# The mask bias of the turned scores: from an identity matmul to a copy into the bank

**Profiler page.** How to read it: one execution, slowest core, us unless ns; L and a number is a source line. 1 busy time by engine, 2 the same in 40 slices (tenths; PEclk the granted TensorE clock), 3 DMA queues, 4 the chain that set the end, 5 groups by cost and what they waited for, 6 DMA issues and landing times.

```text
span 760.9 us, 16594 instructions
## 1 busy us (share of the span) xinstructions
PE 682.2 (90%) x5328; PEld 563.5 (74%) x5328; DVE 421.1 (55%) x1323; ACT 438.7 (58%) x859; POOL 261.2 (34%) x289
## 2 busy tenths in 40 slices
PE   3689999999999999999999999999998988988882
PEld 2567787877778788888888787878787776776652
DVE  2267666666666653535354535444446686676723
ACT  2347767677676755555455646454546666566450
POOL 4636425342344433131314131313133354352111
PEclk9999999999999999999999999999999999999998
DMA  3555545546555442323232323232324544434011
GB/s 108 97 114 138 140 104 113 113 142 181 128 138 126 103 120 57 93 56 91 55 91 56 113 56 114 57 112 58 112 57 125 135 118 107 131 72 99 16 30 41
DMA packets 83427, 74.52 MB, mean 98 GB/s; under 512 B 16048, under 2 KB 82480, under 8 KB 83360
## 3 DMA queue, kind: packets, MB, share of 16 engines
q1 hardware_dynamic: 79968, 68.19, 36.9%
q10 hardware_dynamic: 2272, 2.95, 1.2%
q0 software_dynamic: 1120, 2.53, 1.2%
HBM read 28.69 MB, written 6.29 MB: 46 GB/s over the span
## 4 chain that ended last, share of the span: by engine, by line
PE 69%; issue 10%; DVE 6%; ACT 6%; POOL 5%; DMA 3%; SPq 0%; ACTq 0%; POOLq 0%; DVEq 0%
PE ps_a L419 12%; PE ps_s L462 10%; PE ps_o L519 10%; PE ps_t L504 8%; PE ps_d L585 7%; PE ps_d L574 7%; PE ps_d L548 4%; PE ps_t L500 3%; PE ps_d L531 3%; DVE ps_s L679 2%; ACT probs L870 2%; DVE qf L661 2%; ACT v_c L863 2%; PE ps_d L555 1%; PE ps_a L482 1%
## 5 line engine op out<-in xcount | busy, mean ns | idle before, releaser
L870 ACT ACTIVATE probs<-ps_t 128x512 f32<-128x512 f32 x384 | 229.5, 600 | 207.7 <-PE ps_t L504 204.8
L679 DVE CUSTOM_DVE_ANT_0 ps_s<-ps_s,bias 128x256 f32<-128x256 f32 x384 | 155.8, 448 | 158.0 <-PE ps_s L462 156.1
L673 DVE TENSOR_REDUCE mx<-ps_s 128x2 f32<-128x512 f32 x192 | 132.2, 689 | 94.3 <-PE ps_s L462 93.2
L504 PE MATMUL ps_t<-q_stack,k_first 100*128 100x256 f32 x384 | 113.6, 378 | 0.0
L462 PE MATMUL ps_s<-k_second,q_stack 96*128 96x256 f32 x384 | 91.9, 321 | 15.0 <-DVE mx L679 14.7
L519 PE MATMUL ps_o<-probs,v_c 128*32 128x256 f32 x1536 | 93.4, 384 | 0.7 <-ACT probs L870 0.7
L462 PE MATMUL ps_s<-k_first,q_stack 96*128 96x256 f32 x384 | 86.2, 307 | 4.6 <-ACT k_first L843 3.8
L968 POOL TENSOR_TENSOR q_parts<-qf,q_parts 128x512 fp32r<-128x512 f32 x24 | 30.6, 1276 | 167.2 <-ACT q_parts L836 167.1
L462 PEld LDWEIGHTS ps_s<-k_second,q_stack 96*128 96x128 f32 x384 | 60.8, 192 | 26.6 <-DVE mx L679 24.5
L504 PEld LDWEIGHTS ps_t<-q_stack,k_first 100*128 100x128 f32 x384 | 75.9, 198 | 5.0
L504 PE MATMUL ps_t<-q_stack,k_second 100*128 100x256 f32 x384 | 79.0, 287 | 0.6 <-ACT probs L870 0.6
(11 more groups left out here) (109 smaller groups left out, 1064.9 us busy)
## 6 DMA issues: line engine op xcount, KB each, us to landing
q_stack<-q_parts SPq DMA_DIRECT2D x144, 128.0 KB, 3.2
k_second<-k_parts SPq DMA_DIRECT2D x144, 128.0 KB, 3.4
x_wait<-res SPq DMA_DIRECT2D x16, 256.0 KB, 2.8
xq<-x_wait SPq DMA_DIRECT2D x16, 256.0 KB, 3.0
xkv<-in_ctx SPq DMA_DIRECT2D x16, 256.0 KB, 3.9
res<-x_wait SPq DMA_DIRECT2D x16, 256.0 KB, 2.7
raw<-in_mask SPq DMA_DIRECT2D x16, 256.0 KB, 4.1
xq<-in_x SPq DMA_DIRECT2D x16, 128.0 KB, 3.0
```

The lines of the kernel that those rows point to most:

```text
L504: last = mm(ps_t[slot % 2][:, k * TOKENS:(k + 1) * TOKENS], k_stack[0:MAX_ROWS, pair_of(slot), k * P:(k + 1) * P], q_stack[j][c.p][0:MAX_R ...
L673: nc.vector.tensor_reduce(mx[b.p][:, :, place[0], place[1], place[2]], ps_s[slot % 2][:].rearrange("p (t q) -> p t q", t=HALVES), AXIS.X, ...
L679: nc.vector.tensor_tensor_reduce(at, at, bias[b.p][:, q], 1.0, -HUGE, ALU.add, ALU.max, mx[b.p][:, q, place[0], place[1], place[2]:place[2 ...
L870: nc.scalar.activation(probs[:, block_of(slot), slot % BLOCK_SLOTS], ps_t[slot % 2][:], ACT.Exp, scale=SCALE).then_inc(exp_done, 1)
```

**Old kernel.**

| what | before |
|---|---|
| median of 3 runs | 768.33 us (764.03 to 773.35) |
| profiled execution | 762.77 us, span 760.9 us, granted clock 0.992 |
| TensorE busy | 682.2 us, 90% |
| VectorE busy | 421.1 us, 55% |
| ScalarE busy | 438.7 us, 58% |
| GpSimd busy | 261.2 us, 34% |
| chain that ended last | TensorE 69%, issue 10%, VectorE 6%, ScalarE 6%, GpSimd 5%, DMA 3% |
| TensorE, 60 to 260 us (mostly stage 0) | 190.75 of 200 us busy |
| TensorE, 260 to 500 us | 230.73 of 240 us busy |
| TensorE, 500 to 730 us | 209.80 of 230 us busy |

**Computes.**

```python
def mha(xq, xkv, mask):                       # three times, one per stage
    q, k, v = xq @ Wq + bq, xkv @ Wk + bk, xkv @ Wv + bv     # split into 16 heads
    scores = where(mask, q @ k.T / sqrt(16), -1e9)
    return softmax(scores) @ v @ Wo + bo

x = x + mha(x, x, mask0)                      # stage 0
x = x + mha(x, ctx, mask1)                    # stage 1, with the feed-forward layer
x = x + relu(x @ W1 + b1) @ W2 + b2
x = layernorm(mha(x, ctx, ctx, mask2) + x) * gamma + beta    # stage 2, no biases
```

**Modification.** The identity matmul goes. Before the matmuls of a slot with `second(slot)` false, the bias is copied into the slot's `ps_t` bank: by VectorE for the even bank (slots 0, 4, 8, 12, three slots ahead in VectorE's own order), by ScalarE for the odd bank (slots 1, 5, 9, 13). Every matmul of the turned scores then adds to what stands in its bank; eight small matmuls open both banks once at the start. The count of blocked keys, the second turning of the maxima and the projection of k move from `ps_a` to `ps_o`, with their waits. Some places in `AT` move: the output projection and what depends on it to earlier slots, and ScalarE's taking of k by one slot.

```diff
-    "pe_turn_sums": (3, 3), "dve_normalise": (3, 3), "pe_turn_ctx": 5, "act_take_ctx": 6,
-    "pe_project_out": ((9, 9), (7, 7), (7, 7)), "dve_residual": (10, 8), "dve_norm": 8, "pool_rstd": 9,
+    "pe_turn_sums": (3, 3), "dve_normalise": (3, 3), "pe_turn_ctx": 5, "act_take_ctx": 5,
+    "pe_project_out": ((7, 7), (6, 6), (6, 6)), "dve_residual": (8, 7), "dve_norm": 7, "pool_rstd": 9,
...
-"act_take_k": 7, "act_part_k": 8, "pool_lo_k": 9,
+"act_take_k": 6, "act_part_k": 7, "pool_lo_k": 8,
...
-            def count_blocked(a):
+            def count_blocked(a, d):
                 reached(pe, bias_a_set, a, 1, 1)
-                reached(pe, v_out, a, 1, 1, back=1)
+                reached(pe, k_out, a, HALVES, HALVES, back=1)
+                if d.valid:
+                    reached(pe, sums_out, d, BLOCKS, BLOCKS)
                 for k in range(HALVES):
-                    last = mm(ps_a[:, TOKENS:2 * TOKENS], ones[:], bias_a[:, k, :], ...
+                    last = mm(ps_o[:, TOKENS:2 * TOKENS], ones[:], bias_a[:, k, :], ...
...
             def project_q(a, m):
-                    reached(pe, some_set, a, 1, 1)
-                    reached(pe, m_out, a, BLOCKS, BLOCKS, back=2)
+                    reached(pe, v_out, a, 1, 1, back=1)
...
             def project_k(a, m):
-                    reached(pe, q_out, a, HALVES, HALVES)
-                project(w[a.stage % 2]["k"], ...)
+                    reached(pe, some_set, a, 1, 1)
+                    reached(pe, m_out, a, BLOCKS, BLOCKS, back=2)
+                project(ps_o, w[a.stage % 2]["k"], ...)
...
             def scores_less_max(c, slot):
...
-                    reached(pe, handed, c, 1, 1)
...
                 if not second(slot):
-                    mm(ps_t[slot % 2][:], ident16[:], bias_c[c.p][:].rearrange("p t q -> p (t q)"), start=True, stop=False,
-                       skip_group_check=True)
+                    reached(pe, bias_put[slot % 2], c, PAIRS // 2, slot // 4 + 1)
...
-            def weigh_values(c, j):
+            def weigh_values(c, j, ahead):
                 if j == 0:
                     reached(pe, v_out, c, 1, 1)
+                    reached(pe, m_out, c, BLOCKS, BLOCKS)
+                    if ahead.valid:
+                        reached(pe, k_out, ahead, HALVES, HALVES)
...
         # VectorE
+            def put_bias(c, slot):
+                reached(dve, handed, c, 1, 1)
...
+                    reached(dve, exp_done, c, HEADS, slot - 1)
+                nc.vector.tensor_copy(ps_t[slot % 2][:], bias_c[c.p][:].rearrange("p t q -> p (t q)")).then_inc(bias_put[0], 1)
...
                     if b.valid:
                         row_max(b, k)
+                    slot = (k + 3) % HEADS
+                    of = c if k + 3 < HEADS else b
+                    if of.valid and slot % 4 == 0:
+                        put_bias(of, slot)
...
         # ScalarE
+            def put_bias(c, slot):
+                reached(act, handed, c, 1, 1)
...
+                    reached(act, exp_done, c, HEADS, slot - 1)
+                nc.scalar.copy(ps_t[1][:], bias_c[c.p][:].rearrange("p t q -> p (t q)")).then_inc(bias_put[1], 1)
...
                     if k < LAG and c.valid:
                         exp(c, k + FIRST_T)
+                        if k % 4 == 1 and k + 4 < HEADS:
+                            put_bias(c, k + 4)
+                    if k == LAG - 1 and b.valid:
+                        put_bias(b, 1)
```

More of the change, by code:

```diff
@@ L54 @@
     "pool_bias": 1, "pool_hand_over": 14, "pool_bias_t": 14, "pe_count": 3, "dve_some": 3,
-    "pe_q": (4, 4), "dve_take_q": 4, "act_part_q": 5, "pool_lo_q": 6, "pe_k": (5, 5), "act_take_k": 7, "act_part_k": 8, "pool_lo_k": 9,
+    "pe_q": (4, 4), "dve_take_q": 4, "act_part_q": 5, "pool_lo_q": 6, "pe_k": (5, 5), "act_take_k": 6, "act_part_k": 7, "pool_lo_k": 8,
     "act_k_first": (13, 4), "pe_v": (12, 13), "act_take_v": 1, "act_x_hi": 14, "pool_x_lo": 14,
@@ L216, in build @@
         bias = two("bias", [P, HALVES, TOKENS], BF16)
-        ident16 = sb("ident16", [P, P], BF16)
         bias_a = sb("bias_a", [P, HALVES, TOKENS], BF16)
@@ L265, in build @@
         w_hi, w_lo_first, w_lo_late, x_hi, x_lo = sem("w_hi"), sem("w_lo_first"), sem("w_lo_late"), sem("x_hi"), sem("x_lo")
-        const_set, ident_set, k_cols_set = sem("const_set"), sem("ident_set"), sem("k_cols_set")
+        const_set, k_cols_set = sem("const_set"), sem("k_cols_set")
         in_ready, mask_ready = sem2("in_ready"), sem2("mask_ready")
@@ L275, in build @@
         bias_set, bias_a_set, some_set, handed = sem("bias_set"), sem("bias_a_set"), sem("some_set"), sem("handed")
+        bias_put, t_opened = [sem(f"bias_put{i}") for i in range(2)], sem("t_opened")
         q_out, k_out, v_out = sem("q_out"), sem("k_out"), sem("v_out")
@@ L405, in _, with project @@
             mm = nc.tensor.matmul
-            def count_blocked(a):
+            def count_blocked(a, d):
                 reached(pe, bias_a_set, a, 1, 1)
-                reached(pe, v_out, a, 1, 1, back=1)
+                reached(pe, k_out, a, HALVES, HALVES, back=1)
+                if d.valid:
+                    reached(pe, sums_out, d, BLOCKS, BLOCKS)
                 for k in range(HALVES):
-                    last = mm(ps_a[:, TOKENS:2 * TOKENS], ones[:], bias_a[:, k, :], start=(k == 0), stop=(k == HALVES - 1))
+                    last = mm(ps_o[:, TOKENS:2 * TOKENS], ones[:], bias_a[:, k, :], start=(k == 0), stop=(k == HALVES - 1))
                 last.then_inc(count_mm, 1)
             passes = [(k, left, right) for left, right in ((0, 0), (0, 1), (1, 0)) for k in range(HALVES)]
-            def project(stationary, moving, done, m):
+            def project(to, stationary, moving, done, m):
                 for i, (k, left, right) in enumerate(passes):
-                    last = mm(ps_a[:, m * TOKENS:(m + 1) * TOKENS], stationary[:, left, k, m * P:(m + 1) * P],
+                    last = mm(to[:, m * TOKENS:(m + 1) * TOKENS], stationary[:, left, k, m * P:(m + 1) * P],
                               moving[:, right, k, :], start=(i == 0), stop=(i == len(passes) - 1))
@@ L431, in project_q @@
                     reached(pe, x_lo, a, 2, 1)
-                    reached(pe, some_set, a, 1, 1)
-                    reached(pe, m_out, a, BLOCKS, BLOCKS, back=2)
-                project(w[a.stage % 2]["q"], xq_parts, q_mm, m)
+                    reached(pe, v_out, a, 1, 1, back=1)
+                project(ps_a, w[a.stage % 2]["q"], xq_parts, q_mm, m)
             def project_k(a, m):
@@ L439, in project_k @@
                     reached(pe, x_lo, a, 2, 2)
-                    reached(pe, q_out, a, HALVES, HALVES)
-                project(w[a.stage % 2]["k"], xkv_parts if a.stage else xq_parts, k_mm, m)
+                    reached(pe, some_set, a, 1, 1)
+                    reached(pe, m_out, a, BLOCKS, BLOCKS, back=2)
+                project(ps_o, w[a.stage % 2]["k"], xkv_parts if a.stage else xq_parts, k_mm, m)
             def project_v(a, m):
@@ L446, in project_v @@
                     weights_ready(a, "v")
-                    reached(pe, k_out, a, HALVES, HALVES)
+                    reached(pe, q_out, a, HALVES, HALVES)
                     reached(pe, m_out, a, BLOCKS, 1, back=1)
-                project(xkv_parts if a.stage else xq_parts, w[a.stage % 2]["v"], v_mm, m)
+                project(ps_a, xkv_parts if a.stage else xq_parts, w[a.stage % 2]["v"], v_mm, m)
             def scores(b, slot):
@@ L470, in turn_max @@
                 reached(pe, max_lo, c, BLOCKS, j + 1)
+                to = ps_o if j else ps_a
                 if j == 0:
@@ L473, in turn_max @@
                     if a.valid:
-                        reached(pe, k_out, a, HALVES, HALVES)
+                        reached(pe, q_out, a, HALVES, HALVES)
                 else:
-                    reached(pe, m_out, c, BLOCKS, 1)
+                    if c.u_min >= 1:
+                        reached(pe, sums_out, previous(c), BLOCKS, BLOCKS)
                     if c.u_min + 1 < UNITS:
-                        reached(pe, v_out, c, 1, 2)
+                        reached(pe, k_out, c, HALVES, 2 * HALVES)
                 if c.u_min == 0 and j == 0:
@@ L481, in turn_max @@
                 for q in range(HALVES):
-                    last = nc.tensor.transpose(ps_a[0:4 * BLOCK_PAIRS, q * P:(q + 1) * P],
+                    last = nc.tensor.transpose(to[0:4 * BLOCK_PAIRS, q * P:(q + 1) * P],
                                                mx_parts[:, q].bitcast(F32).rearrange("p h c r -> p (h c r)"), ident[:])
@@ L491, in scores_less_max @@
                         pe.wait_ge(signs_in, 16 * SIGNS)
-                        pe.wait_ge(ident_set, 1)
-                    reached(pe, handed, c, 1, 1)
                 if slot % BLOCK_SLOTS == 0:
@@ L594, in step @@
                     if a.valid and k == AT["pe_count"]:
-                        count_blocked(a)
+                        count_blocked(a, d)
```

(40 more changed lines are left out.)

**Predicted.** The prediction took TensorE, busy 90% of the span, as the bound. Stage effects of 16 - 3 + 10 = +23 us, less perhaps 10 given back, made 768 + 13 = 781 us, range 748 to 802.

**Outcome.** Slower: a run takes 5.2% more time than it did.

The changed kernel took 807.77 us (median of 4 runs, 802.0 to 810.26) against 766.18 us for the kernel before beside it: ratio 1.052, 95% interval 1.042 to 1.062, so 5% slower. The prediction of 781 us (748 to 802) had the direction right and the size too small.

A forecast was written before the change was run, and what follows sets the result against it.

The forecast's parts named there:

- An identity matmul is worth 0.23 us of TensorE: Each of the 192 removed identity matmuls, partly overlapped by the following pair, costs TensorE about 0.23 us, 44 us in all.
- A stall of about 1.3 us where VectorE's copy falls between close slots: At an even slot, VectorE's copy behind the row maximum ends late, stalling TensorE about 1.3 us where 0.23 was saved.
- A net loss of only 0.4 to 0.6 us at such a place: Per slot group at VectorE's late copies: some of the stall is absorbed, since TensorE waited for a maximum anyway.
- a gain of 0.4 us per unit: Second stage, whole change: about -0.4 us per unit, against about +2.0 in the first and +1.2 in the third.
- a long filler hides the copy: Where a long filler such as the hidden layer's 1.89 us of matmuls stands between, nothing is lost and the saving stays.
- ScalarE's copies in time, and so a gain: ScalarE's 96 copies, 0.6 to 0.7 us each, follow an exp two slots ahead of use and should be in time.
- The moves worth about 10 us: Earlier projections and freed waits give perhaps 10 us back; the count no longer waiting for v gives up to 10.
- nearly back to back: TensorE, where the change acts, is busy 90% of the span almost without gaps; ScalarE and VectorE mostly wait for it.
- the copies as forecast: Net effect by stage over 8 units each: 16 - 3 + 10 = +23 us, before perhaps 10 us given back.

**Why the prediction had the direction but not the size.**

**The main cause.** The bias copy of VectorE comes too late for TensorE. VectorE runs in order, and its copy was put behind the row maximum of a slot whose scores TensorE had only just issued; TensorE, two matmul groups later, waits for maximum and copy together, in the changed kernel 76 times, 1.2 us on average, up to 1.5 us, and 92.6 us in all. With VectorE's copies alone, and everything else of the change but ScalarE's copies kept, the kernel took 799.5 us; with no copy at all 719.9 us. Thus 80 of the 88 us that separate the changed kernel (807.8 us) from the same kernel with identity matmuls are there with VectorE's copies by themselves. With VectorE's copy moved ahead of the row maximum, the same work took 758.2 us and the wait was 2.5 us.

**An identity matmul is worth 0.23 us of TensorE: right.** From start to start, a matmul pair with the identity ahead of it takes 0.47 us and without it 0.24 us.

**A stall of about 1.3 us where VectorE's copy falls between close slots: right.** The recorded idle time at slot 8 of a first-stage unit was 1.33 us, and the copy took 0.73 us where 0.6 to 0.7 us had been estimated.

**A net loss of only 0.4 to 0.6 us at such a place, because TensorE would have waited for a maximum anyway: this is the step that failed.** Hardly anything was absorbed. Against the kernel with the moves and no copies, VectorE's copies lengthen a first-stage unit from 23.1 to 26.7 us and a third-stage unit from 24.4 to 28.3 us, which is 0.9 to 1.0 us for each of four copies, twice the estimate. The existing wait that was set against the stall was only 0.17 us. For the second stage a gain of 0.4 us per unit was forecast for the change as a whole; its copies by VectorE add 2.1 us (35.4 to 37.5 us), as two exposed places lose about 1.2 us each (1.64 us from the scores of slot 6 to the turned scores of slot 8 instead of 0.24 us, less the 0.23 us of the identity). The two behind the feed-forward layer's matmuls save 0.2 us each; there the forecast, that a long filler hides the copy, held.

**ScalarE's copies in time, and so a gain: wrong in the first stage, right in the second.** They were in time: TensorE's wait for them was 1.2 us in all. But each takes 0.59 us in ScalarE's own order, ahead of work that TensorE needs next. With ScalarE's copies alone the kernel took 744.9 us, 25 us more than with none, although TensorE had 22 us less to do by the 0.23 us of each identity matmul. A first-stage unit took 24.5 instead of 23.1 us, and 26.2 us where the clock fell as well; a second-stage unit took 35.0 instead of 35.4 us. The prediction asked only whether the copy would be ready and not what stood behind it in the queue.

**The moves worth about 10 us: four times too small.** The moves are those of the count, the second maxima and k into the other bank, of places in the table, and of the taking of the context ahead of an exponential in ScalarE's order. With them and no copies the kernel took 719.9 us against 763.9 us: 44 us. In the second stage a unit lost 2.35 us of waits on TensorE between the same pieces of work, of which the count's wait for v, the one that was counted on, is 0.6 us; the largest, 1.28 us, lies around the output projection. The others were left out because the list of waits showed too little: 2.5 us of idle time in two units, about half of what the moves gave back there. Records of matmuls hide the rest: in both kernels the turning of the context reads 0.60 us, while the next group starts 0.74 us after it in the kernel before and 0.35 us after it with the moves. So the prediction's "nearly back to back" at 90% busy was wrong. Taken from start to start the waits were plain in the trace of the kernel before. The Trainium skill, "Trainium Kernel Development and Optimization", section Performance Expectations, calls matmul busy time a bad measure of how close a kernel is to its limit, since matmuls are pipelined, and names the share of the weight loads as one of two good ones. The traces agree: TensorE's busy time fell by 17 us with the moves (682.2 to 664.9 us) though no matmul of the loop went, and the weight loads went from 74% to 79% of the span.

**The direction was partly luck.** The moves gained 44 us and the copies lost 88 us, where 10 and 23 were forecast. With the moves at their measured worth and the copies as forecast, the sum would have been 768 - 44 + 23 = 747 us, a faster kernel; it came out slower because the copies cost almost four times their forecast.

**The clock was left out.** It read 0.948 in the changed kernel and 0.992 before, with stretches at the lower of its two levels (1.2 instead of 2.4 GHz) in the first and third stages, where TensorE stood idle for 0.7 to 1.5 us ahead of every fourth slot. A first-stage unit with such a stretch took 27.8 us, one without 26.2 us; in the third stage it was 30.8 and 27.7 us. Six and two units of the profiled execution had one, so the falls cost there about 16 us, an estimate from these differences. With zeros added by TensorE while it would have waited, in first-stage units only, the falls went away in those units: the first ten units took 261.2 instead of 269.3 us, and the kernel 798.6 us. The Trainium skill, "TensorE: Matmul & The Clock Gate", section What's actually happening, says that the throttled clock is the default and activity lifts it; the run with zeros agrees (0.96 without and 0.99 with them from 60 to 260 us). The falls are the smaller part: VectorE's copies alone gave 799.5 us with the clock at 0.99 from 60 to 260 us.

**Still open.** Why the clock falls in one kernel and not in another with the same waits is not settled: with VectorE's copies alone it stayed at 0.99 in that stretch with TensorE busy 161 of 200 us; with VectorE's copy ahead of the maximum it was 0.97 in the same stretch, with TensorE busy 182 us. Over the whole span it goes with the identity matmuls that are left and not with the waits for VectorE's copies: 0.992 and 0.984 with all 192 (the kernel before and the moves alone), 0.970 and 0.963 with 96 (VectorE's copies alone, 93 us of these waits, and ScalarE's alone, none), 0.948 and 0.942 with none (92.6 and 2.5 us). No run changed the one without the other work, so this is not shown as a cause. What ScalarE's copies would cost at other places in its order was not tried.

**What to carry to other kernels.**

An instruction taken off a full engine is paid where the engine that takes it over runs in order: ask what its queue still waits for ahead of the new work, and what stands behind it, not whether it has idle time in total. A short matmul of 0.23 us was cheaper in its own place than a copy of 0.59 or 0.73 us on engines that were idle for over 40% of the time in the kernel before. Measure gaps of TensorE from start to start, and test each part of a bundled change alone: here the moves of banks and places were worth 6% by themselves, and the loss by the copies hid it.

**What the runs showed of the hardware that was not expected.**

- A copy of 128x512 from bfloat16 in SBUF to a PSUM bank takes 730 ns on VectorE and 589 ns on ScalarE.
- In the changed kernel TensorE's granted clock fell and rose within single units of the first stage (1.00, 0.83, 1.00 in the three stretches of 10 us from 140 us on), and 160 matmuls of zeros in its waits (five of 512 columns at a time) made the first ten units 8 us shorter in all.
- A busy share of TensorE that differs by 3 points, 90% in the kernel before and 93% with the moves alone, stood for spans of 760.9 and 715.7 us with the same matmuls in the loop.
